# Two graph layers on eight cores: the mask row spread by TensorE, another order of the first products, a split of hop1 by tile, and a new table of places

## The chip, the cores and the metric

The kernel runs on the 8 NeuronCores of one Trainium2 chip. The 16 graphs of the batch are shared out two to a core, and no core speaks to another. The metric is the device time of the slowest core in microseconds (us), from the start to the end of one execution. The engines are named as in the profile: PE is TensorE (matrix products), PEld its loading of stationary operands, DVE is VectorE, ACT is ScalarE, POOL is GpSimd and SP is SyncE, which issues every transfer here.

## What is computed

For each graph there are x (512 nodes by 256 features), a 0/1 adjacency adj (512 by 512) and a node mask. Cut to what matters, with one graph in mind:

```
qkv = x @ W_qkv                                  # 8 heads of 64
dots = q @ k.T / 8, masked by nodemask rows and columns
attn = 0.33 * softmax(dots) + 0.33 * adj + 0.33 * exp(-adj)   # all masked
x = layernorm(x + concat(attn @ v) @ W_out + b_out)
Xw = x @ Wv + bv
e = leaky_relu(Xw @ aw[:256] (by sender) + Xw @ aw[256:] (by receiver) + ab)
T = adj * exp(e), each row divided by its sum
H = sum over k of (T^k x) @ Wk[k] + bk[k], k = 0, 1, 2
out = layernorm(x + relu(H))
```

## The kernel before, in words

**Split products.** Most fp32 products are made from three products of fp32r operands. A tile is split into a high part, which ACT writes as a rounded copy (L931, names ending in _hi), and a low part, which DVE (L1128) or POOL (L506, L509, L523) writes as the difference (_lo). PE then makes hi-hi, hi-lo and lo-hi and sums them in a PSUM bank (split_product, L613 to L621). So between a product and the next product made from it stand one ACT and one DVE instruction.

**Attention of one graph.** Rows are cut into four tiles of 128 and the heads go in pairs, which gives 32 units (8 heads by 4 tiles). For each unit PE makes the score (score_pair, L796, two units at once, six products), DVE adds the column mask, scales by the row mask and takes the negated maximum (negated_scores, L1086), ACT takes the exponent and the row's sum (exponent, L1004), DVE inverts the sum (L1102), ACT or POOL scales the probabilities (scale_probs: ACT L1016 for even units, POOL L1310 for odd ones), PE transposes the four blocks (turn, L815), DVE adds the edge term and writes the turned tile (take_turned, L1104), and PE weighs the values by halves of a head pair (weigh, L823, 16 products).

**The masks at the start.** SP loads a column form of the mask (mask_col_u8, L577) and, for each graph, the mask row broadcast over 128 partitions (load_mask, L539). At place "masks" DVE casts the columns (L1140), waits for the broadcast row, and writes column_bias (L1076) and row_neg_scale (L1082). ACT writes mask_pair from mask_in at "pair_masks" (L948), four instructions a graph.

**Layer 1 of one graph.** hop0 is x1 @ W0 with two score columns; source_score turns one of them (L774); edge_score, alpha_exp, alpha_mult, alpha_split and alpha_low write the unnormalised T and its split (edge_hi, edge_lo). hop12 gives x1 @ W1 and x1 @ W2; diffuse2 multiplies T by x1 @ W2, DVE divides by the row sums and adds x1 @ W1 (hop1, L1230 to L1238); hop1_split splits that; diffuse1 multiplies T by it; DVE sums, applies the relu, adds x1 and takes statistics (L1243, L1249, L1252); moments1 and normalize1 end a tile, and SP stores each tile of the last graph by itself. The last diffusions are written by diffuse_rows (L676): diffuse2 goes by sender (all four receivers for sender 0, then sender 1 and so on), diffuse1 by receiver. hop1_split comes as two pieces of two tiles.

**What sets the order.** Nothing is scheduled by dependence. A core runs four plans one after the other: BEFORE (first weights and first products), FIRST (graph 1's attention), SECOND (graph 2's attention beside graph 1's layer 1) and LAST (the end of graph 2). Each plan has 32 slots. Tables of numbers (lines 35 to 128) give every job, side job and part of a unit a place in slots; Plan (L157) sorts them once for PE (matrix) and once for the others, where a job's reader stands at its place plus a lag. ACT, DVE and POOL walk the same sorted list, each taking its own part, strictly in order. Five PSUM banks go round as a ring among scores and jobs (follow, L195). Semaphores (Signal, L219) hold an instruction until its inputs are there. EARLY transposes of the identity and keep_clock products fill PE at places where it would stand idle (AHEAD of them behind BEFORE, AFTER_OUT and AFTER_DIFFUSE in LAST).

## Time and profile before

| | us |
|---|---|
| median of the 3 runs shown | 210.97 |
| the lowest of them | 210.65 |
| the profiled execution's own time | 210.84 |
| its slowest core's span (core 2) | 209.1 |
| spans of the eight cores | 206.4 to 209.1 |

The span runs from the first to the last instruction of a core; the execution's own time holds 1.7 us more around it. The profile was taken on all cores, and the views below are of core 2 where no other is named.

### The profile page before, as it was taken

How to read it: one execution, taken by the hardware profiler on the slowest of the kernel's cores; microseconds unless marked ns; L12 is line 12 of the kernel's file. 1: busy time of each engine (PE TensorE's matmuls, PEld its weight loads, DVE VectorE, ACT ScalarE, POOL GpSimd, SP SyncE). 2: the span in 40 equal slices, each digit the busy share in tenths (PEclk: the TensorE clock that was granted, in tenths of full speed). 3: DMA queues.
4: the chain of work that ended last, by engine and by line, in shares of the span. 5: the costliest groups of instructions: out<-in, count | busy, mean ns of one | idle time of the engine just before them, and what ended most of it. 6: DMA issues, size and time to landing. Idle time of an engine off the chain costs nothing.

```text
span 209.1 us, 3940 instructions; the slowest of 8 cores (206.4 to 209.1 us)
## 1 busy us (share of the span) xinstructions
PE 191.0 (91%) x1302; PEld 150.8 (72%) x1302; DVE 164.0 (78%) x533; ACT 130.0 (62%) x286; POOL 101.0 (48%) x96
## 2 busy tenths in 40 slices
PE   7387999999999999999999999989999899899670
PEld 7365687866766777669876778756889699788670
DVE  0334889999989897979998999999556589993593
ACT  3227999678978797738567674798930223491412
POOL 1007785746427438561654537289960103293123
PEclk9958999999999999999999999999999999999696
DMA  4793954021000000000000030000000000000032
GB/s 118 247 321 91 282 128 148 2 49 54 0 5 0 0 0 3 0 2 6 0 0 3 0 102 0 3 0 0 3 0 0 5 0 0 3 2 0 0 103 100
DMA packets 8852, 9.30 MB, mean 44 GB/s; under 512 B 1536, under 2 KB 7552, under 8 KB 8832
## 3 DMA queue, kind: packets, MB, share of 16 engines
q1 hardware_dynamic: 8832, 9.05, 14.8%
q8 instruction: 11, 0.18, 0.3%
q14 instruction: 9, 0.07, 0.1%
HBM read 8.00 MB, written 1.05 MB: 43 GB/s over the span
## 4 chain that ended last, share of the span: by engine, by line
PE 79%; DVE 8%; ACT 4%; issue 3%; DMA 3%; SPq 1%; POOL 0%; POOLq 0%; DVEq 0%
PE turned_bank L820 14%; PE job_bank L618 13%; PE out_bank L843 13%; PE job_bank L620 11%; PE job_bank L619 11%; PE job_bank L810 10%; DMA mask_in<-in_nodemask_dram 3%; PE job_bank L672 1%; PE job_bank L673 1%; PE job_bank L674 1%; ACT k_hi L931 1%; ACT probs L1008 1%; ACT mask_pair L948 1%; PE turned_bank L843 1%; DVE hop L1236 1%
## 5 line engine op out<-in xcount | busy, mean ns | idle before, releaser
L1310 POOL TENSOR_SCALAR probs<-probs,row_inv 128x512 f32<-128x512 f32 x32 | 50.8, 1588 | 31.0 <-DVE row_inv L1102 31.0
L1093 DVE CUSTOM_DVE_ANT_0 probs<-job_bank,column_bias,row_neg_scale 128x512 f32<-128x512 f32 x64 | 47.1, 747 | 1.6 <-issue 1.6
L1008 ACT ACTIVATE probs<-probs,exp_bias 128x512 f32<-128x512 f32 x64 | 45.5, 713 | 2.4 <-DVE exp_bias L1093 2.4
L1111 DVE TENSOR_TENSOR turned<-turned_bank,edge_sent 128x512 f32<-128x512 f32 x64 | 42.5, 681 | 3.5 <-PE turned_bank L820 2.3
L820 PE MATMUL turned_bank<-ident,probs 128*128 128x128 f32 x256 | 35.5, 277 | 0.1
L820 PEld LDWEIGHTS turned_bank<-ident,probs 128*128 128x128 f32 x256 | 28.6, 140 | 8.9 <-issue 6.3
L1016 ACT ACTIVATE probs<-probs,row_inv 128x512 f32<-128x512 f32 x32 | 22.9, 717 | 10.4 <-DVE row_inv L1102 10.3
L1291 POOL TENSOR_TENSOR rstd<-var,neg_half 128x1 f32<-128x1 f32 (+1 forms) x12 | 7.8, 651 | 35.9 <-DVE var L1122 35.9
L843 PE MATMUL out_bank<-turned,value 128*64 128x256 f32 x192 | 23.4, 385 | 0.8 <-DVE head_lo L1128 0.8
L618 PE MATMUL job_bank<-x_hi,wqk_hi 128*128 128x512 f32 x32 | 15.0, 467 | 4.3 <-DVE x_lo L1128 4.3
L843 PEld LDWEIGHTS out_bank<-turned,value 128*64 128x64 f32 x192 | 12.7, 136 | 8.5 <-issue 1.9
L810 PE MATMUL job_bank<-k_hi,q_hi 64*128 64x512 f32 x64 | 14.7, 453 | 1.2 <-DVE k_lo L1128 1.1
L518 POOL TENSOR_TENSOR edge<-edge,adjacent 128x512 f32<-128x512 f32 x8 | 11.0, 1385 | 7.9 <-ACT edge L968 7.9
L1332 POOL TENSOR_TENSOR edge_sent<-edge_sent,adjacent 128x512 f32<-128x512 f32 x8 | 10.5, 1313 | 7.9 <-ACT edge_sent L957 7.8
L620 PE MATMUL job_bank<-x_hi,wqk_lo 128*128 128x512 f32 x32 | 13.6, 425 | 0.0
L619 PE MATMUL job_bank<-x_lo,wqk_hi 128*128 128x512 f32 x32 | 13.6, 424 | 0.0
L618 PEld LDWEIGHTS job_bank<-x_hi,wqk_hi 128*128 128x128 f32 x32 | 6.5, 204 | 9.0 <-DVE x_lo L1128 4.7
L810 PE MATMUL job_bank<-k_lo,q_hi 64*128 64x512 f32 x64 | 12.8, 391 | 0.0
L810 PE MATMUL job_bank<-k_hi,q_lo 64*128 64x512 f32 x64 | 12.7, 389 | 0.0
L1008 ACT ACTIVATION_READ_ACCUMULATOR probs<-probs,exp_bias 128x1 f32 x64 | 12.2, 190 | 0.0
L506 POOL TENSOR_TENSOR wqk_lo<-adjacent,wqk_hi 128x512 fp32r<-128x512 f32 x3 | 3.8, 1284 | 15.6 <-ACT wqk_hi L871 15.6
L618 PE MATMUL job_bank<-w_hi,x_hi 128*128 128x512 f32 (+1 forms) x30 | 10.9, 363 | 0.1
(183 smaller groups left out, 470.6 us busy)
## 6 DMA issues: line engine op xcount, KB each, us to landing
adjacent<-in_adj_t_dram SPq DMA_DIRECT2D x4, 512.0 KB, 7.0
x_turned<-in_x_t_dram SPq DMA_DIRECT2D x4, 256.0 KB, 5.8
adjacent<-in_W_qk_dram SPq DMA_DIRECT2D x4, 256.0 KB, 6.3
mix<-in_x_dram SPq DMA_DIRECT2D x2, 512.0 KB, 3.9
edge<-in_W_v_dram SPq DMA_DIRECT2D x1, 512.0 KB, 8.1
hop<-in_L_gnn_W_out_dram SPq DMA_DIRECT2D x1, 512.0 KB, 13.1
out_dram<-y SPq DMA_DIRECT2D x1, 512.0 KB, 4.5
out_dram<-adjacent SPq DMA_DIRECT2D x4, 128.0 KB, 1.8
```

The lines of the kernel that those rows point to most:

```text
L518: queue.tensor_tensor(weights, weights, adjacent[s - 1][:, index, :], ALU.mult).then_inc(alpha_written[index].sem, 1)
L618: nc.tensor.matmul(dst, a_hi, b_hi, start=(n == 0), stop=False)
L619: nc.tensor.matmul(dst, a_hi, b_lo, start=False, stop=False)
L620: last = nc.tensor.matmul(dst, a_lo, b_hi, start=False, stop=(n == len(pairs) - 1))
L810: last = nc.tensor.matmul(banks[head][:, :], q[rows, pair % 2, cols], k[rows, pair % 2, :], start=(step == 0), stop=(step == 2))
L820: last = nc.tensor.transpose(turned_bank[u % 2][:, tile(j)], unit_probs(s - back, u)[:, tile(j)], ident[:, :])
L843: last = nc.tensor.matmul(dst[head * DH:(head + 1) * DH, cols], weights, turned[:, head, j, cols], start=(j == 0), stop=(j == NT - 1))
L1008: nc.scalar.activation(half, half, ACT.Exp, bias=exp_bias[:, u % STATS:u % STATS + 1], scale=-1.0, accum_out=row_sum[:, i:i + 1]).then_inc ...
L1016: nc.scalar.activation(half, half, ACT.Copy, scale=row_inv[:, i:i + 1]).then_inc(probs_written[u % 2].sem, 1)
L1093: nc.vector.tensor_tensor_reduce(out=unit_probs(s, u), in0=bank[plan.bank["score", u]][:, :], in1=column_bias[:, :], scale=row_neg_scale[: ...
L1111: nc.vector.tensor_tensor(turned[:, u % 2, :, i * P:(i + 1) * P], turned_bank[u % 2][:, :].rearrange("p (j i) -> p j i", j=NT), receivers( ...
L1310: nc.gpsimd.tensor_scalar(half, half, row_inv[:, i:i + 1], None, ALU.mult).then_inc(probs_written[u % 2].sem, 1)
```

## The change

It does six things.

- **Mask row.** mask_in is no longer loaded as a broadcast, and the column form is dropped. SP loads both graphs' masks as one row of 1024 bytes on one partition; ACT copies it to bf16 (mask_cast); PE multiplies a column of ones by each graph's row (2 products of 512 columns, into out_bank and turned_bank) and each tile of the row by ones (8 products of 2 columns, into mask_pairs). DVE reads mask_col and column_bias from PSUM, ACT copies both rows to mask_in.
- **First products.** The first key and query are made by first_product: both hi-hi products first, then the two with x_lo, then the two with the low weights, each with a wait of its own. The key now stands ahead of the query.
- **hop1 by tile.** The last graph's hop1_split is four pieces of one tile, and the last diffuse1 begins by sender: senders 0 and 1 for all four receivers, then senders 2 and 3 receiver by receiver.
- **Four scaling semaphores** instead of two: probs_written counts by unit modulo 4. Which engine scales which unit stays as it was.
- **POOL's scaling** is a tensor_tensor with row_inv broadcast over 512 columns instead of a tensor_scalar.
- **All tables of places** are new, EARLY goes from 26 to 40, and AHEAD from 2 to 6, into the ring's last bank.

The diff, cut to its core (of the tables one line stands for all):

```diff
-    (9.857, "query", 0, 1.934), (22.82, "key", 0, 3.548)]
+    (16.753, "key", 0, 3.331), (17.072, "mask_rows", 0, 3.172), (25.961, "query", 0, 0.04)]
...
-EARLY = 26
-AHEAD = 2
+EARLY = 40
+AHEAD = 6
...
-        probs_written = [every(f"probs_written{n}", UNITS // 2) for n in range(2)]
+        probs_written = [every(f"probs_written{n}", UNITS // NT) for n in range(NT)]
...
-                    sp.dma_start(mask_col_u8[:, :], mask_cols).then_inc(mask_cols_loaded, 16)
-                    load_mask(0)
+                    sp.dma_start(mask_row_u8[:, :], nodemask.rearrange("(a b) n -> a (b n)", a=1)).then_inc(mask_loaded, 16)
...
+            def first_product(dst, cols, plan, s):
+
+                pe.wait_ge(qkv_high[0], 1)
+                for t in range(KT):
+                    high_written.wait(pe, s, plan.split["x_split", t] + 1)
+                    nc.tensor.matmul(dst, wqk_hi[:, 0, t, cols], x_hi[:, t, :], start=(t == 0), stop=False)
+                for t in range(KT):
+                    split_written.wait(pe, s, plan.split["x_split", t] + 1)
+                    nc.tensor.matmul(dst, wqk_hi[:, 0, t, cols], x_lo[:, t, :], start=False, stop=False)
+                pe.wait_ge(qkv_split[0], 1)
+                for t in range(KT):
+                    last = nc.tensor.matmul(dst, wqk_lo[:, 0, t, cols], x_hi[:, t, :], start=False, stop=(t == KT - 1))
+                return last
...
+                by_sender = NT if name == "diffuse2" else NT // 2
+                order = [(i, j) for j in range(by_sender) for i in range(NT)]
+                order += [(i, j) for i in range(NT) for j in range(by_sender, NT)]
...
+            def mask_rows():
+
+                pe.wait_ge(mask_row_written, 1)
+                pe.wait_ge(mask_row_cast, 1)
+                for g in range(B):
+                    nc.tensor.matmul((out_bank, turned_bank[1])[g][:, :], ones_row[0:1, :], mask_row[0:1, g * N:(g + 1) * N],
+                                     start=True, stop=True)
+                for t in range(B * NT):
+                    last = nc.tensor.matmul(mask_pairs[:, t, :], mask_row[0:1, tile(t)], ones_row[0:1, 0:2],
+                                            start=True, stop=True)
+                last.then_inc(mask_rows_done, 1)
...
-                    hop1_written.wait(act, g, 2 * index + 2)
+                    hop1_written.wait(act, g, index + 1 if g == s else 2 * index + 2)
...
+                elif name == "mask_rows":
+                    act.wait_ge(mask_rows_done, 1)
+                    column_bias_written.wait(act, 0, 1)
+                    for g in range(B):
+                        nc.scalar.activation(mask_in[:, g, :], (out_bank, turned_bank[1])[g][:, :], ACT.Copy
+                                             ).then_inc(mask_in_written, 1)
...
-                nc.gpsimd.tensor_scalar(half, half, row_inv[:, i:i + 1], None, ALU.mult
-                                        ).then_inc(probs_written[u % 2].sem, 1)
+                nc.gpsimd.tensor_tensor(half, half, row_inv[:, i:i + 1].broadcast_to([P, N]), ALU.mult
+                                        ).then_inc(probs_written[u % NT].sem, 1)
```

**PE at the start.** Before, behind the transposes stand the first query and then the first key:

```order
L626 MATMUL turned_bank<-ident 128x128 x25
L618 MATMUL job_bank<-x_hi,wqk_hi 128x512 [waits qkv_split0,split_written]
L619 MATMUL job_bank<-x_lo,wqk_hi 128x512
L620 MATMUL job_bank<-x_hi,wqk_lo 128x512
L618 MATMUL job_bank<-x_hi,wqk_hi 128x512
L619 MATMUL job_bank<-x_lo,wqk_hi 128x512
```

After, the first key in its new order, the mask's products, and the first query:

```order
L629 MATMUL turned_bank<-ident 128x128 x39
L636 MATMUL job_bank<-x_hi,wqk_hi 128x512 [waits high_written,qkv_high0]
L636 MATMUL job_bank<-x_hi,wqk_hi 128x512 [waits high_written]
L639 MATMUL job_bank<-x_lo,wqk_hi 128x512 [waits split_written] x2
L642 MATMUL job_bank<-x_hi,wqk_lo 128x512 [waits qkv_split0]
L642 MATMUL job_bank<-x_hi,wqk_lo 128x512
L871 MATMUL out_bank<-mask_row,ones_row 128x512 [waits mask_row_cast,mask_row_written]
L871 MATMUL turned_bank<-mask_row,ones_row 128x512
L874 MATMUL turned_bank<-ones_row,mask_row 128x2 x8
L636 MATMUL job_bank<-x_hi,wqk_hi 128x512 [waits high_written,qkv_high0]
```

The wait for the low parts has moved from the first product to the third and the fifth; ten short products came in between key and query.

**ACT at the start, after.** Behind the two copies of x stand these rows (BEFORE, and the first of FIRST):

```order
L904 ACTIVATE wqk_hi<-adjacent 128x512 [waits qkv_loaded0]
L977 ACTIVATE mask_row<-mask_row_u 1x1024 [waits mask_loaded]
L904 ACTIVATE wqk_hi<-adjacent 128x512 [waits qkv_loaded1]
L964 ACTIVATE k_hi<-job_bank 128x512 [waits job_done]
L982 ACTIVATE mask_in<-out_bank 128x512 [waits column_bias_written,mask_rows_done]
L982 ACTIVATE mask_in<-turned_bank 128x512
L964 ACTIVATE q_hi<-job_bank 128x512 [waits job_done]
L999 ACTIVATE edge_sent<-adjacent 128x4x128 [waits adj_loaded00]
```

The copy of the mask row, the second weights' copy and the two mask_in copies now stand ahead of q_hi.

**PE at the last weighing (plan LAST).** Before, the weighing of the last half stands right behind the last turn:

```order
L820 MATMUL turned_bank<-ident,probs 128x128 [waits turned_written,probs_written1]
L820 MATMUL turned_bank<-ident,probs 128x128 x3
L843 MATMUL turned_bank<-turned,last_value 64x256 [waits turned_written]
L843 MATMUL turned_bank<-turned,last_value 64x256 x7
L618 MATMUL job_bank<-hop_hi,edge_hi 128x258 [waits split_written]
```

After, both halves of the last head pair stand behind the last turn:

```order
L839 MATMUL turned_bank<-ident,probs 128x128 [waits turned_written,probs_written3]
L839 MATMUL turned_bank<-ident,probs 128x128 x3
L862 MATMUL out_bank<-turned,last_value 64x256 [waits turned_written,value_kept,split_written]
L862 MATMUL out_bank<-turned,last_value 64x256 x7
L862 MATMUL turned_bank<-turned,last_value 64x256 [waits turned_written]
L862 MATMUL turned_bank<-turned,last_value 64x256 x7
```

The half that needs the last turned tile now has the other half between it and the turn.

## Rows read from the trace of the kernel before

**Rows 1.** The page: the chain that ended last, by engine
```profile
PE 79%; DVE 8%; ACT 4%; issue 3%; DMA 3%; SPq 1%; POOL 0%; POOLq 0%; DVEq 0%
```

**Rows 2.** Windows: length, busy (count) by engine, granted clock, DMA share, GB/s
```profile
10.00:15.00 5.00, 3.50 (x8) 2.81 (x9) 1.45 (x3) 0.53 (x2) 0.00 (x0) 0.58 1.07 360
...
50.00:70.00 20.00, 20.00 (x149) 14.11 (x146) 17.99 (x61) 16.38 (x38) 10.51 (x9) 1.00 0.00 1
```

**Rows 3.** Spans and granted clock of three cores
```profile
core 0: 208.9 us, clock 0.977
...
core 2: 209.1 us, clock 0.967
...
core 7: 208.6 us, clock 0.970
```

**Rows 4.** Timeline of the start, core 2: start us, us, engine, line, operation
```profile
1.42 5.81 PE L626 MATMUL turned_bank<-ident 128*128 128x128 f32 x26 [1.42 <-POOL ident L1283]
...
7.17 0.63 ACT L871 ACTIVATE wqk_hi<-adjacent 128x512 fp32r<-128x512 f32 x1 [2.74 <-DMA adjacent<-in_W_qk_dram]
...
8.89 0.43 DVE L1076 TENSOR_SCALAR column_bias<-mask_in 128x512 bf16<-128x512 uint8 x1 [1.34 <-DMA mask_in<-in_nodemask_dram]
...
11.50 0.80 PE L618 MATMUL job_bank<-x_hi,wqk_hi 128*128 128x512 f32 x1 [4.28 <-DVE x_lo L1128]
...
18.49 0.50 PE L810 MATMUL job_bank<-k_hi,q_hi 64*128 64x512 f32 x2 [1.08 <-DVE k_lo L1128]
```

**Rows 5.** The same view, core 0: its copy of the first weights
```profile
9.87 0.63 ACT L871 ACTIVATE wqk_hi<-adjacent 128x512 fp32r<-128x512 f32 x1 [5.31 <-DMA adjacent<-in_W_qk_dram]
```

**Rows 6.** Groups by line: busy, mean ns of one, idle before them
```profile
L1310 POOL TENSOR_SCALAR probs<-probs,row_inv 128x512 f32<-128x512 f32 x32 | 50.8, 1588 | 31.0 <-DVE row_inv L1102 31.0
...
L518 POOL TENSOR_TENSOR edge<-edge,adjacent 128x512 f32<-128x512 f32 x8 | 11.0, 1385 | 7.9 <-ACT edge L968 7.9
...
L1128 DVE TENSOR_TENSOR q_lo<-job_bank,q_hi 128x512 fp32r<-128x512 f32 x8 | 5.5, 685 | 3.8 <-ACT q_hi L931 3.8
...
L871 ACT ACTIVATE wv_hi<-edge 128x1024 fp32r<-128x1024 f32 x1 | 1.1, 1052 | 0.0
```

**Rows 7.** Chain of waits: start us, us, what; blocks of TensorE
```profile
24.53 2.11 ACT mask_pair L948 x4
...
28.12 1.10 PE turned_bank L820 x8
...
32.89 1.60 PE job_bank L810 x12
...
37.49 0.24 PE job_bank L620
...
87.07 0.89 PE job_bank L810 x6
```

**Rows 8.** Waits: us in total, times, longest us
```profile
PE job_bank L672 <- DVE hop_lo L1128: 2.4, 1, 2.4
...
PEld turned_bank L843 <- DVE turned L1111: 1.1, 1, 1.1
...
PEld out_bank L843 <- DVE head_lo L1128: 1.0, 1, 1.0
```

**Rows 9.** Core 7: issue of the load of Wv, and its landing after it
```profile
12.55 0.70 SPq L588 DMA_DIRECT2D last_value<-in_L_gnn_Wv_dram  x1
...
last_value<-in_L_gnn_Wv_dram SPq DMA_DIRECT2D x1, 256.0 KB, 13.6
```

**Rows 10.** Window of core 4: transposes of the identity only
```profile
4.70:5.80 1.10, 1.10 (x12) 1.00 0.95 80
```

**Rows 11.** Timeline of VectorE at the end, core 2
```profile
191.55 0.16 DVE L1230 TENSOR_SCALAR alpha_sum<-turned_bank 128x1 f32<-128x1 f32 x1 [3.14 <-PE turned_bank L674]
...
198.46 0.48 DVE L1243 SCALAR_TENSOR_TENSOR adjacent<-job_bank,alpha_inv,adjacent 128x256 f32<-128x256 f32 x1 [1.96 <-PE job_bank L674]
```

**Rows 12.** The same view, core 5
```profile
197.23 0.48 DVE L1243 SCALAR_TENSOR_TENSOR adjacent<-job_bank,alpha_inv,adjacent 128x256 f32<-128x256 f32 x1 [0.72 <-PE job_bank L674]
```

More of the change, by code:

```diff
@@ L35 @@
 BEFORE_JOBS = [
[L36 removed]
+    (16.753, "key", 0, 3.331), (17.072, "mask_rows", 0, 3.172), (25.961, "query", 0, 0.04)]
 BEFORE_SIDE = [
[L39 removed]
+    (1.261, "x_split", 0), (6.208, "x_split", 1), (9.114, "weights", 0), (9.144, "mask_cast", 0),
+    (13.268, "weights", 1)]
 FIRST_JOBS = [
[L42 removed]
@@ L116 @@
[L116 to L122 removed]
+    (0.248, "edge_sum", 0), (0.402, "edge_exp", 0), (0.75, "weights", 2), (0.76, "weights", 3),
@@ L180, in __init__ @@
         self.others = [item[1:] for item in others]
-        jobs = [item for item in self.matrix if item[0] not in ("score", "turn", "weigh")]
+        jobs = [item for item in self.matrix if item[0] not in NO_RING + ("score",)]
         self.order = {item: n for n, item in enumerate(jobs)}
@@ L1015, in scale_probs @@
                 inv_written.wait(act, s, u + 1, back=back)
-                nc.scalar.activation(half, half, ACT.Copy, scale=row_inv[:, i:i + 1]).then_inc(probs_written[u % 2].sem, 1)
+                nc.scalar.activation(half, half, ACT.Copy, scale=row_inv[:, i:i + 1]).then_inc(probs_written[u % NT].sem, 1)
             def step(s, plan):
```

225 lines of the change are left out of this document (116 added, 109 removed), and 39 rows, old and new, of tables (LAST_JOBS, LAST_SIDE).

## The prediction

> **What bounds the kernel now.** I read the chain that ended last, then the windows, then the start and the end in the timeline. The chain gives 79% to PE [rows 1], and the window from 50 to 70 us shows PE busy for all 20.00 us at the full granted clock [rows 2]. From the first score at 18.49 us [rows 4] to the last diffusions PE is never out of work for long: the waits that VectorE ends there are 1.0 us at a weighing for head_lo and 1.1 us at the last weighing for a turned tile [rows 8]. So every microsecond by which the first scores and turns come earlier is kept, if the other engines follow, and a step that is moved in the middle is worth only the wait it takes away. At the start PE stands 4.3 us before its first product at 11.50 [rows 4], because DVE sits in its queue on the broadcast mask row and runs column_bias only at 8.89 [rows 4]; x_lo and the low weights are queued behind it. By then the granted clock has fallen: 0.58 on average from 10 to 15 us [rows 2], that is mostly the lower of the two levels (1.2 of 2.4 GHz). At the end PE waits 2.4 us for hop_lo [rows 8].
>
> **The start.** I follow core 2, the slowest. The first weights' high part is ready at 7.80 (7.17 and 0.63) [rows 4]. The 26 transposes take 5.81 us, 0.22 each [rows 4]; on core 4 twelve of them take 1.10 us, 0.09 each, once the clock has risen [rows 10]. Fourteen more at 0.09 to 0.22 cost 1.3 to 3.1 us; I take 1.6, as the clock of this core must have risen by 7.2, so they end at 8.8 and the first product begins there. A 512-column product steps on by 0.24 us [rows 7]; six of them end the key at 10.2. x_lo and the low weights cost two or three DVE instructions of 0.69 [rows 6] and are ready by then, as nothing on DVE waits for a mask now. Then the path to the first score goes through ACT and DVE: k_hi 0.6 (the 0.63 of an ACT copy [rows 4]), k_lo 0.69 [rows 6], the cast of mask_col 0.2, column_bias from PSUM between the 0.43 that it takes from SBUF [rows 4] and the 0.69 of a DVE read of PSUM [rows 6] (I take 0.6), two mask_in copies 1.2, q_hi 0.6, q_lo 0.69, and 0.1 for semaphores: 4.7 us, so the first score stands at 14.9. PE needs less in that time: ten mask products (two of 0.24 and eight short ones; no row shows a product of 2 columns, so between nothing and 0.24 each, I take 0.06), 1.0 us; the query 1.4; six keep_clock products 0.7; the next key job 1.4: it ends at 14.7. That key job stood behind the first score before, so 1.4 us of PE's work are done early.
>
> ACT becomes the next bound. From q_hi's end at 14.1 to the first scaled unit it has: one edge exponent and two weight copies (three of 0.63), k_hi 0.6, mask_pair x4 2.11 [rows 7], the wide copy of W_v 1.05 [rows 6], q_hi 0.6, two units' exponents 1.5 and the scaling 0.7. That is 8.45 us, so turn 0 comes at 22.6. PE's own work to there ends at 21.5 (four pairs of scores at 0.8 to 0.9 [rows 7], two jobs of 1.4, steps between them), which leaves about 1.1 us of waiting. Turn 1 waits for POOL: two low parts of W_v, at 1.39 each by the nearest two-tensor row [rows 6], and the scaling, 1.4, behind W_v's copy at 20.5 give 24.7, and att_product (1.3 us of PE) lies in that time. Before, turn 0 began at 28.12 [rows 7] with the same work behind it, less one turn of 0.44. **The start is worth 28.1 + 0.4 - 24.7 = 3.8 us on core 2.** Below nothing it cannot be there unless a transfer is late.
>
> On other cores it is worth less. On core 0 the first weights' copy begins at 9.87 [rows 5] instead of 7.17, which leaves PE idle from 7.4 to 10.5, and I expect its clock to fall: then 12 products, the masks, the fillers and the key job at half speed end at 19.3, turn 1 at 27.8, and 2.1 us are won. On core 7 W_v's transpose lands at 12.55 + 13.6 = 26.15 [rows 9], and att_product, now ahead of turn 1, waits for it: turn 1 at 27.6, which leaves 0.5 us won.
>
> **The middle.** Scores now come in 25 runs on PE instead of 19. A run of two pairs takes 1.60, of one pair 0.89 [rows 7], so six more runs cost 6 x 0.18 = 1.1 us; runs of turns and weighings get fewer (39 to 34, 16 to 14), which gives back about as much. Of the two waits the last weighing's goes, since another half, 1.9 us, now stands between the last turn and it; head_split 1 stands further ahead of its weighing, so that wait should go too: 2.1 us, of which I take 1.8, as new places can bring small waits. The scaling on POOL: no row shows a broadcast operand. Two-tensor rows stand at 1385 ns, the present form at 1588 [rows 6]; I take 1.4 and keep 1.4 to 2.0. It costs nothing either way while POOL is idle for 31.0 us ahead of those 32 instructions [rows 6]. The Trainium skill, GPSIMD Engine Reference, sections Elementwise and Engine selection, says the opposite of these rows: a one-input operation is roughly at line rate (1.8 cycles an element), a two-input one is bound by the one read port (2.6), an estimated 0.3 us more for 512 elements; by it POOL would gain 11 us of work, still inside its idle time. The four semaphores cost nothing: POOL and ACT scale the same units in turn.
>
> **The end.** I count from the first alpha_sum, 191.55 [rows 11]. hop1 of tile 0 stands 0.9 later, its split can be written at 193.6 (after tile 1's three instructions), and PE begins at 193.7 instead of 195.5. Splits 2 and 3 come at 196.1 and 196.5, since each tile costs DVE 0.8 and each split 0.42; so the first tile of diffuse1 ends at 197.2, 5.7 us after the start. On core 5 it stands at 197.23 already [rows 12], with the same start: there DVE's three instructions a tile bound the rest, and nothing is won. On core 2 it stands at 198.46 [rows 11], because the clock fell in the 2.4 us wait [rows 8]; without that wait 1.2 us are won. Before d1 of the last tile DVE now has three moments instead of two, 0.3 us more, against one fewer earlier.
>
> **The sum.** Against the spans [rows 3]: core 2, 209.1 - 3.8 - 1.8 - 1.2 = 202.3; core 0, which lost no clock at its end, 208.9 - 2.1 - 1.8 = 205.0; core 7, 208.6 - 0.5 - 1.8 - 1.2 = 205.1. The slowest core decides: 205.1, and 1.7 us around the span give 206.8. The profiled execution's 210.84 is within 0.1 of the median 210.97, so I correct nothing.
>
> **Rivals.**
>
> *The clock stays low at the start.* For it: it fell on core 2 during 4.3 us of waiting [rows 2, 4], and the first product may again have to wait. The twelve products, the masks, the fillers and the key job then cost 5.1 us more than at the upper level, which takes the first score to 19.8 and leaves 0.3 us of the start. With the rest as above the slowest core is at 207.0 (core 0 with a later landing) and the time at 208.7. Against it: the clock rose on core 4 while nothing but transposes ran, and they close the gap now [rows 10]. The Trainium skill, TensorE: Matmul & The Clock Gate, section PE-mode transpose, says that transposes do not count as activity; by that rule the 40 warm nothing, and this rival holds on all cores. The row speaks against the rule.
>
> *The new places bring waits of their own.* The tables were moved everywhere, and ACT is full from 15 to 28 us. If the two waits stay and one more of their size comes, the time is 206.8 + 1.8 + 1.0 = 209.6.
>
> *All cores gain as core 2 does.* Where landings are even, the slowest core is at 203.3 and the time at 205.0.
>
> *Slower.* The broadcast scaling on POOL is dear. Up to the idle 31.0 us, 0.97 per unit [rows 6], it is hidden; from 1.59 + 0.97 = 2.56 us on POOL bounds each pair of units. Loss beyond that is 32 times the excess, and 0.27 us of it eats the whole gain of 4.2 and as much again: 215.5 at 2.8 us. The nearest rows, 1.39 and 1.59, are far below. A broadcast scalar also reads no second tile.
>
> **How the numbers follow.** Forecast 206.8 (205.9 to 207.9): 0.45. All cores gain: 0.2. Clock low: 0.17. New waits: 0.15. Slower: 0.03. The range reaches from 204.6 to 209.6. A measurement of this kernel tells about 2% from no change, here 4.2 us, so the line lies at 206.75, inside my own forecast: of its 0.45 a little under half is below, with the 0.2 that makes faster 0.41; slower 0.03; the same 0.56.
>
> **What would show it.** Right: the first score at 14 to 17 us on all cores, the clock of most cores at 1.0 from 8 us on, turn 1 near 24.7 on core 2, no wait over 0.5 us at the last weighing, the first L1284 of the last graph 5.7 us behind its first L1271 on every core, and POOL's scaling at 1.3 to 1.6 us. Wrong: a clock near 0.5 from 10 to 15 us; waits of PE for inv, probs or turned tiles between 25 and 190 us that add up to over 2 us; or a scaling over 2 us.

## The result, and the profile after

The changed kernel takes 203.51 us (median of 4 runs, 203.19 to 203.89) against 210.93 for the kernel before on the same chip: a ratio of 0.9652 [0.9628, 0.9677], 3.3 us below the forecast and 1.1 below its range. The profiled execution took 203.41 us. The medians in the table of experiments below hold every execution, and the ratios leave out the slow ones, in which some cores ran longer at a lower clock, so I reckon from the ratios (best had too few others for one).

I cut the span at two points that every core passes: PE's second turn (turn 1) and the first alpha_sum of the last graph. Where the timeline shows the two first turns as one row of eight transposes, as it does before the change, turn 1 is the fifth of them. From the timelines of PE and DVE, in us:

| core | turn 1, before / after | turn 1 to alpha_sum | alpha_sum to end | span |
|---|---|---|---|---|
| 0 | 29.98 / 24.23 | 162.90 / 160.83 | 15.98 / 16.34 | 208.9 / 201.4 |
| 2 | 28.62 / 24.32 | 162.93 / 160.84 | 17.57 / 16.34 | 209.1 / 201.5 |
| 5 | 28.67 / 24.10 | 162.89 / 160.90 | 16.05 / 16.23 | 207.6 / 201.2 |
| 7 | 28.14 / 23.46 | 162.91 / 160.84 | 17.51 / 16.23 | 208.6 / 200.5 |

The start gives 4.3 to 5.8 us on these four (3.2 on core 1, where it was shortest before), the middle 2.0 to 2.1 on every core, the end 1.1 to 1.3 where the clock fell before and a loss of 0.2 to 0.4 where it didn't. No core lags: the spread over eight cores was 2.7 us and is 1.5.

Spans and clock of cores 0, 2, 3 (the slowest) and 7, to set against [rows 3]:

```profile
core 0: 201.4 us, clock 0.992
...
core 2: 201.5 us, clock 0.989
core 3: 201.7 us, clock 0.992
...
core 7: 200.5 us, clock 0.988
```

Windows of core 2, columns as in [rows 2]. From 10 to 15 us PE is busy for 4.83 us instead of 3.50 and the granted clock is 1.00 instead of 0.58; the middle was full before and is full now:

```profile
10.00:15.00 5.00, 4.83 (x33) 3.82 (x33) 2.13 (x5) 3.50 (x8) 1.69 (x2) 1.00 1.01 331
50.00:70.00 20.00, 20.00 (x148) 13.61 (x148) 19.25 (x63) 18.45 (x41) 6.00 (x6) 1.00 0.01 1
```

Timeline of the start on core 2, for [rows 4]. The transposes end at 8.2 (ends are modelled and overlap the next start) and the first product, at 7.98, follows them with no idle time noted; the first score stands at 14.22 instead of 18.49. The wait of 4.28 us has gone:

```profile
1.42 6.81 PE L629 MATMUL turned_bank<-ident 128*128 128x128 f32 x40 [1.42 <-POOL ident L1325]
...
5.78 0.63 ACT L904 ACTIVATE wqk_hi<-adjacent 128x512 fp32r<-128x512 f32 x1 [0.54 <-DMA adjacent<-in_W_qk_dram]
...
7.98 0.71 PE L636 MATMUL job_bank<-x_hi,wqk_hi 128*128 128x512 f32 x2
...
10.98 0.68 DVE L1117 TENSOR_SCALAR column_bias<-out_bank 128x512 bf16<-128x512 f32 x1
...
14.22 0.49 PE L829 MATMUL job_bank<-k_hi,q_hi 64*128 64x512 f32 x2 [0.17 <-DVE q_lo L1169]
...
24.32 0.64 PE L839 MATMUL turned_bank<-ident,probs 128*128 128x128 f32 x4
```

POOL's scaling in the groups, for [rows 6]: 1076 ns instead of 1588, with more idle time ahead of it:

```profile
L1354 POOL TENSOR_TENSOR probs<-probs,row_inv 128x512 f32<-128x512 f32 x32 | 34.4, 1076 | 40.3 <-DVE row_inv L1143 40.3
```

PE's waits on core 2, for [rows 8]: neither head_lo nor the last turned tile costs 1 us any more, and hop_lo has come down from 2.4 to 0.5:

```profile
PE job_bank L621 <- DVE k_lo L1169: 0.7, 1, 0.7
...
PEld out_bank L862 <- DVE turned L1152: 0.7, 2, 0.4
...
PE job_bank L689 <- DVE hop_lo L1169: 0.5, 1, 0.5
```

VectorE at the end of core 2, for [rows 11]: 5.99 us from the first alpha_sum to the first L1284 (was 6.91, and 5.67 on core 5):

```profile
185.16 0.16 DVE L1271 TENSOR_SCALAR alpha_sum<-job_bank 128x1 f32<-128x1 f32 x1 [1.87 <-PE job_bank L691]
...
191.15 0.48 DVE L1284 SCALAR_TENSOR_TENSOR adjacent<-job_bank,alpha_inv,adjacent 128x256 f32<-128x256 f32 x1 [1.18 <-PE job_bank L691]
```

### The profile page after: what moved, and what is told of

Read it like the earlier page. It is cut to its first block, busy times and chain, and to the rows that moved or that the text cites. A ratio compares the mean times of both kernels' runs of the same rounds, so it can differ in the third digit from the quotient of the medians.

```text
span 201.7 us, 4007 instructions; the slowest of 8 cores (200.2 to 201.7 us)
## 1 busy us (share of the span) xinstructions
PE 189.4 (94%) x1330; PEld 149.3 (74%) x1330; DVE 167.3 (83%) x535; ACT 133.2 (66%) x291; POOL 83.5 (41%) x97
## 3 DMA queue, kind: packets, MB, share of 16 engines
q1 hardware_dynamic: 8402, 8.92, 14.1%
HBM read 7.87 MB, written 1.05 MB: 44 GB/s over the span
## 4 chain that ended last, share of the span: by engine, by line
PE 80%; DVE 10%; issue 4%; ACT 3%; POOL 1%; POOLq 0%; DVEq 0%; ACTq 0%
PE turned_bank L839 14%; PE out_bank L862 13%; PE job_bank L829 12%; PE job_bank L621 10%; PE job_bank L623 9%; PE job_bank L622 9%; PE turned_bank L629 4%; PE job_bank L689 1%; DVE turned L1152 1%; ACT mask_pair L990 1%; PE job_bank L691 1%; PE job_bank L690 1%; PE job_bank L744 1%; DVE k_lo L1169 1%; DVE edge_sent L1194 1%
## 5 line engine op out<-in xcount | busy, mean ns | idle before, releaser
L1354 POOL TENSOR_TENSOR probs<-probs,row_inv 128x512 f32<-128x512 f32 x32 | 34.3, 1074 | 40.5 <-DVE row_inv L1143 40.4
L1152 DVE TENSOR_TENSOR turned<-turned_bank,edge_sent 128x512 f32<-128x512 f32 x64 | 41.5, 682 | 6.3 <-PE turned_bank L839 6.0
L839 PE MATMUL turned_bank<-ident,probs 128*128 128x128 f32 x256 | 34.6, 277 | 0.0
L1058 ACT ACTIVATE probs<-probs,row_inv 128x512 f32<-128x512 f32 x32 | 22.9, 716 | 5.0 <-DVE row_inv L1143 4.9
L1335 POOL TENSOR_TENSOR rstd<-var,neg_half 128x1 f32<-128x1 f32 (+1 forms) x12 | 7.1, 595 | 41.9 <-DVE var L1163 41.8
L862 PEld LDWEIGHTS out_bank<-turned,value 128*64 128x64 f32 x192 | 12.7, 136 | 8.2 <-issue 2.1
L829 PE MATMUL job_bank<-k_hi,q_hi 64*128 64x512 f32 x64 | 15.4, 475 | 1.3 <-DVE edge L1238 0.5
L621 PE MATMUL job_bank<-x_hi,wqk_hi 128*128 128x512 f32 x28 | 12.1, 431 | 0.7 <-DVE k_lo L1169 0.7
L829 PEld LDWEIGHTS job_bank<-k_hi,q_hi 64*128 64x128 f32 x64 | 6.1, 183 | 8.6 <-issue 4.8
L623 PE MATMUL job_bank<-x_hi,wqk_lo 128*128 128x512 f32 x28 | 11.1, 395 | 0.0
L622 PE MATMUL job_bank<-x_lo,wqk_hi 128*128 128x512 f32 x28 | 11.0, 394 | 0.0
L623 PE MATMUL job_bank<-w_hi,x_lo 128*128 128x512 f32 (+1 forms) x30 | 10.3, 343 | 0.0
```

Of the source, the lines that this page charges most:

```text
L621: nc.tensor.matmul(dst, a_hi, b_hi, start=(n == 0), stop=False)
L622: nc.tensor.matmul(dst, a_hi, b_lo, start=False, stop=False)
L623: last = nc.tensor.matmul(dst, a_lo, b_hi, start=False, stop=(n == len(pairs) - 1))
L829: last = nc.tensor.matmul(banks[head][:, :], q[rows, pair % 2, cols], k[rows, pair % 2, :], start=(step == 0), stop=(step == 2))
L839: last = nc.tensor.transpose(turned_bank[u % 2][:, tile(j)], unit_probs(s - back, u)[:, tile(j)], ident[:, :])
L862: last = nc.tensor.matmul(dst[head * DH:(head + 1) * DH, cols], weights, turned[:, head, j, cols], start=(j == 0), stop=(j == NT - 1))
```

## The experiments

| run | median us | ratio to before |
|---|---|---|
| changed kernel | 203.51 | 0.9652 [0.9628, 0.9677] |
| masks_late | 210.46 | 0.9972 [0.9945, 0.9999] |
| early26 | 202.94 | 0.9623 [0.9591, 0.9655] |
| low_first | 203.43 | 0.9642 [0.9624, 0.9660] |
| ahead2 | 203.25 | 0.9630 [0.9614, 0.9646] |
| pool_scalar | 203.28 | 0.9635 [0.9619, 0.9651] |
| lean | 206.26 | 0.9753 [0.9713, 0.9793] |
| row_broadcast | 209.80 | 0.9925 [0.9897, 0.9952] |
| plain_64k | 203.33 | 0.9641 [0.9617, 0.9666] |
| broadcast_behind | 203.36 | 0.9643 [0.9619, 0.9667] |
| broadcast_constants_late | 214.88 | 1.0171 [1.0130, 1.0211] |
| constants_mid | 207.99 | 0.9861 [0.9826, 0.9895] |
| best | lowest 210.71 | none |
| best2 | 206.33 | 0.9779 [0.9749, 0.9809] |
| old_places | 208.49 | 0.9874 [0.9841, 0.9907] |
| old_places_receiver | 206.74 | 0.9814 [0.9776, 0.9852] |
| old_places_weigh | 210.16 | 0.9979 [0.9960, 0.9998] |
| old_places_broadcast | 211.23 | 1.0005 [0.9978, 1.0032] |
| by_receiver | 204.04 | 0.9659 [0.9631, 0.9687] |

0.01 of ratio is 2.1 us.

### Parts of the start, one at a time

**masks_late** is the kernel before with DVE's mask work behind x_lo.

```diff
-    (4.178, "masks", 0), (5.752, "x_split", 0), (6.661, "weights", 0), (9.248, "x_split", 1), (13.953, ...
+    (5.752, "x_split", 0), (6.661, "weights", 0), (9.248, "x_split", 1), (12.5, "masks", 0), (13.953, ...
```

> The kernel before with one number changed: DVE's place for the masks goes from ahead of the two x_lo and the low weights to behind them. The transfers, the 26 transposes and everything else stay. Theory (DVE's queue and the idle of PE behind it made the start of before slow, and made it differ between cores): first product at 8 to 9.5 us instead of 11.5, first score about 1.5 to 2.5 us earlier, the clock does not fall at the start on most cores; median 208 to 209 (2 to 3 us won) and spans of the cores nearer together than 206.4 to 209.1. Rival (the late landing of the weights and of W_v transposed on single cores decides the slowest core): core 0 and core 7 stay at 208 to 209 us of span, and the time stays within 0.7 us of before.

The first product came at 7.1 to 10.1 us and the first score at 12.7 to 17.7, but the spans were 202.5 to 208.6 and the time only 0.6 us shorter (0.0 to 1.2 by the interval). One core of the profile (core 7) kept all of it: clock up from 4.2 us on, span 202.5. The others lost it again, with clock falls somewhere between 8 and 28 us. On core 5 PE waited 3.0 us before its first product and 3.2 us before the first score (for k_lo), and it ended last:

```profile
core 5: 208.6 us, clock 0.968
...
core 7: 202.5 us, clock 0.991
```

Early products without cover move the idle time; they don't remove it. The theory falls as to the size.

**early26**, **low_first**, **ahead2** and **pool_scalar** are the changed kernel with one part back each; **lean** has all four back.

```diff
-EARLY = 40
+EARLY = 26
...
-AHEAD = 6
+AHEAD = 2
...
-                nc.gpsimd.tensor_tensor(half, half, row_inv[:, i:i + 1].broadcast_to([P, N]), ALU.mult
+                nc.gpsimd.tensor_scalar(half, half, row_inv[:, i:i + 1], None, ALU.mult
```

low_first, with hi-hi, hi-lo and lo-hi of one tile after the other:

```diff
+                pe.wait_ge(qkv_split[0], 1)
+                for t in range(KT):
+                    split_written.wait(pe, s, plan.split["x_split", t] + 1)
...
-                for t in range(KT):
-                    split_written.wait(pe, s, plan.split["x_split", t] + 1)
...
-                pe.wait_ge(qkv_split[0], 1)
```

> The changed kernel with 26 transposes of the identity ahead of the first product instead of 40. Theory (the other fourteen close the gap and keep the clock up): they end near 7.4 us, PE stands idle 1 us or less until the weights' copy (7.3 us) as nothing on DVE blocks any more; the clock stays up on most cores, so the time is within 0.5 us of the changed kernel, perhaps 0.5 lower as the first product begins up to 1.3 us earlier. Rival (the fourteen carry the start): the clock falls again from 8 to 15 us on several cores and the time is 2 to 4 us longer.

> The changed kernel with the first key and query made tile by tile (hi-hi, hi-lo, lo-hi), so that the first product waits for the low weights and x_lo as before. Theory: the low weights are ready about 0.7 us behind the high ones (one DVE instruction), so the first product begins 0 to 0.8 us later, the clock stays up, and the time is 0 to 0.6 us longer. Rival (hi-hi first is what keeps PE's clock through the start): the clock falls from 8 to 15 us on several cores and 2 us or more are lost.

> The changed kernel with 2 filler products behind the first query instead of 6. Theory (with the first products begun by 8.7 us the clock is up and the short gap ahead of the first score, 1.5 us more without them, does not bring it down): within 0.4 us of the changed kernel. Rival (the fillers hold the clock between the query and the first score): on several cores the clock falls between 12 and 22 us, and the time is 1.5 to 4 us longer.

> The changed kernel with POOL's scaling as a tensor_scalar with a scalar for each partition, as before; the four semaphores stay. Theory (POOL is never what PE waits for): each of the 32 takes 1.57 instead of 1.04 us, POOL is busy 17 us longer in its idle time, and the time is within 0.4 us of the changed kernel. Rival (the new places were found with the faster instruction and lean on it): PE waits for probs at the turns of odd units, 0.1 to 0.5 us each at 32 places, and the time is 2 us or more longer.

> The changed kernel with four of its parts taken back at once: 26 transposes, 2 fillers behind the query, the first products tile by tile with the low parts, POOL's scaling as tensor_scalar. Left are the mask row by TensorE, the new tables, the last diffusion and the semaphores. Theory (none of the four carries the gain, alone or together): within 0.7 us of the changed kernel, 202.6 to 204.0. Rival (each covers for the others, as fillers and early products both hold the clock): the clock falls at 8 to 15 us on several cores and the time is 205.5 or more.

Each alone is worth nothing that these runs can measure: the interval of each overlaps the changed kernel's. Taken back together they cost 2.1 us (0.9753 against 0.9652), more than the theory allowed: they cover for one another. In lean the first product comes as early as in the changed kernel (8.17 on core 3), but PE stood idle ahead of it and the clock fell. Core 3 of lean, PE's first product in the timeline and the window around it, and last the same window of core 3 in the changed kernel:

```profile
8.17 0.80 PE L636 MATMUL job_bank<-x_hi,wqk_hi 128*128 128x512 f32 x1 [2.13 <-DVE wqk_lo L519]
```

```profile
5.00:11.50 6.50, 4.37 (x18) 2.82 (x17) 1.17 (x2) 2.46 (x4) 1.28 (x1) 0.74 0.98 289
```

```profile
5.00:11.50 6.50, 6.50 (x43) 5.64 (x42) 1.77 (x3) 2.69 (x4) 1.30 (x1) 1.00 0.94 296
```

That happened on cores 1, 3 and 4 of lean, on core 3 of early26, and on none in the changed kernel's profile. The fourteen transposes carry no work and put the first score back by 0.9 us (mean 14.5 against 13.5 on the other seven cores of early26); they insure the core whose weights are somewhat late. Against a landing of 9.4 us they don't: the clock fell under 40 transposes too (core 6 of by_receiver, core 5 of broadcast_behind).

The order of the first products looks like such an insurance as well, though only one pair of cores shows it. Core 1 of low_first and core 7 of row_broadcast have 40 transposes and begin the copy of the first weights at 8.41 and 8.36 us. Hi-hi first lets PE wait 1.15 us, and the clock stays up; tile by tile it waits 2.46 us for the low weights, and the clock is at its lower level for nearly 6 us. Turn 1 stands at 29.3 us on the first and at 24.8 on the second. The first product and the window from 11 to 17 us, of low_first and then of row_broadcast:

```profile
9.82 0.50 PE L636 MATMUL job_bank<-x_hi,wqk_hi 128*128 128x512 f32 x1 [2.46 <-DVE wqk_lo L519]
...
11.00:17.00 6.00, 6.00 (x26) 4.25 (x25) 1.93 (x5) 2.91 (x6) 0.97 (x2) 0.51 0.81 260
```

```profile
9.05 0.73 PE L641 MATMUL job_bank<-x_hi,wqk_hi 128*128 128x512 f32 x2 [1.15 <-ACT wqk_hi L909]
...
11.00:17.00 6.00, 5.79 (x40) 4.18 (x37) 2.81 (x9) 4.51 (x10) 3.21 (x3) 1.00 1.04 261
```

pool_scalar has POOL at 1601 ns for each scaling again, and the same time: the scaling is hidden.

### The broadcast transfer

**row_broadcast** is the changed kernel with the old broadcast load issued at its old place, into a tile that nothing reads; **plain_64k** loads as many bytes from 128 different rows there; **broadcast_behind** issues the broadcast behind b_out.

```diff
+                    sp.dma_start(mask_spare[:, :], nodemask[bass.ds(0, 1)].broadcast_to([P, N])
+                                 ).then_inc(spare_loaded, 16)
...
+                    sp.dma_start(mask_spare[:, :], adj_t_dram[0, 0:P, 0:P]
             load_adj(0)
```

> The changed kernel with one more transfer: the mask row of the first graph, broadcast over 128 partitions into a tile that nothing reads, issued behind the first weights where the kernel before has its own. Theory (the gain of the changed kernel on its late cores comes from transfers too: the broadcast row stood ahead of the next weights): the second to fourth parts of W_qk land 0.7 to 2.5 us later (8.5 to 11 instead of 7.6 to 8.7), W_v and its transpose 1 to 3 us later on some cores, q of the second pair and turn 0 follow, and the slowest core loses 1 to 2.5 us: 204.5 to 206. Rival (landings are not what the first turns wait for; only DVE's wait for the row cost time): within 0.4 us of the changed kernel.

> The run row_broadcast with another source for the idle transfer: 64 KB as well, in 128 rows of 512 bytes, but each partition reads its own row of adj instead of all the same one. Theory (it is the extra packets and bytes in the queue at this place, not that they read one address): the second part of W_qk lands at 9.1 to 10.1 as with the broadcast, hop_constants' transfers at 19 to 20 us on several cores, median 206.5 to 210. Rival (128 reads of one row of 512 bytes are what is slow): within 1 us of the changed kernel, 203 to 204.5.

> The run row_broadcast with the idle broadcast issued behind the last of the first transfers (b_out) instead of behind the first weights. Theory (only what it stands ahead of counts): no landing that a first step waits for moves, median within 0.5 us of the changed kernel, 203.0 to 204.0. Rival (the broadcast disturbs all transfers in flight wherever it stands): 205 or more.

The idle broadcast takes back 5.8 us of the 7.3, over twice what its theory had. The same bytes from different rows take back nothing, nor does the broadcast at a later place: the theory of packets and bytes falls, and the place counts. The column form of the mask and the second graph's row were not put back; the landings below leave little for them, as those of row_broadcast are within 0.5 us of before on average. Mean landings of the eight profiled cores, in us from the span's start:

| | 2nd W_qk | W_v | bk | W_v transposed (latest core) |
|---|---|---|---|---|
| before | 9.7 | 16.4 | 18.4 | 22.4 (26.2) |
| changed | 8.1 | 14.9 | 16.1 | 19.7 (22.9) |
| row_broadcast | 9.5 | 16.6 | 18.9 | 22.0 (24.6) |
| plain_64k | 8.9 | 15.5 | 17.0 | 20.3 (22.2) |
| broadcast_behind | 8.3 | 15.2 | 16.3 | 19.6 (22.3) |

bk, the three biases, is itself a broadcast load; it lands 0.9 to 1.7 us behind W_v in the changed kernel and up to 3.8 us behind it in row_broadcast. Why 64 KB issued some 4 us earlier do that is open. The windows show where the time goes: from 6 to 9 us the DMA engines are busy for 0.74 of the time on average over the cores and move 196 GB/s, against 1.00 and 276 in the changed kernel, 0.93 and 254 in plain_64k, 0.99 and 284 in broadcast_behind, and 0.70 and 170 before. So behind the early broadcast they stand partly idle. Core 5 of row_broadcast, then of plain_64k (the last two columns):

```profile
6.00:9.00 3.00, 3.00 (x25) 2.81 (x24) 0.69 (x1) 1.58 (x2) 0.00 (x0) 1.00 0.59 163
```

```profile
6.00:9.00 3.00, 2.84 (x22) 2.48 (x21) 1.05 (x2) 1.58 (x3) 0.00 (x0) 1.00 0.91 226
```

What the late bk does to the cores is in the trace of core 4 (the timeline of DVE and PE, then a window):

```profile
20.31 1.05 DVE L1096 TENSOR_TENSOR bk_sum<-mix 128x256 f32<-128x256 f32 x1 [1.37 <-DMA mix<-in_L_gnn_bk_dram]
21.39 1.37 DVE L1098 TENSOR_TENSOR bk_sum<-bk_sum,mix 128x256 f32<-128x256 f32 x1
...
24.34 0.50 PE L834 MATMUL job_bank<-k_hi,q_hi 64*128 64x512 f32 x2 [3.32 <-DVE q_lo L1174]
```

```profile
25.10:31.80 6.70, 6.70 (x28) 5.96 (x27) 4.04 (x13) 2.61 (x6) 2.56 (x3) 0.50 0.89 234
```

DVE stands in its queue at hop_constants for bk, and q_lo stands behind it; PE waits 3.3 us for q_lo, and the clock is at its lower level for the next 6.7 us. Core 4 ends at 207.3, core 2, whose bk landed at 17.0, at 200.9. DVE waits 1.4 us for bk, and the two sums, which now run beside wv_lo on POOL, then take 2.4 us. In the changed kernel core 4 does the same sums at once, in 0.9 us:

```profile
18.04 0.41 DVE L1091 TENSOR_TENSOR bk_sum<-mix 128x256 f32<-128x256 f32 x1
18.48 0.43 DVE L1093 TENSOR_TENSOR bk_sum<-bk_sum,mix 128x256 f32<-128x256 f32 x1
```

**broadcast_constants_late** and **constants_mid** are row_broadcast with hop_constants later; **best** and **best2** are the changed kernel with the same two places and 30 transposes.

```diff
-    (3.239, "weights", 4), (3.264, "hop_constants", 0),
+    (3.239, "weights", 4), (14.113, "hop_constants", 0),
...
+    (3.239, "weights", 4), (6.6, "hop_constants", 0),
```

> The run row_broadcast once more (the changed kernel with the broadcast mask row as a transfer that nothing reads), with one number changed: hop_constants, at which DVE stands in its queue for the small transfers behind W_v, goes from place 3.264 to 14.113 of the first graph, where the tables of before had it. Theory (the broadcast pushes those transfers from about 16.5 to 19 or 20 us; DVE waits for them ahead of q_lo of the second pair, PE runs dry for 3 us and its clock falls at 24 to 26 us): the fall goes on most cores, turn 0 is back at 22.5 to 23.5, mean span of the cores 201.5 to 202.5 instead of 204.4, median 203.7 to 205. Rival (the later landing of W_v transposed, ahead of turn 1, or of the second W_qk part costs as much): the median stays over 207.

> The changed kernel with two numbers changed: hop_constants at place 14.113 instead of 3.264, and 30 transposes instead of 40. Theory (both take slack out of the start without a new risk): transposes end at 6.7 to 7.6, first score 13.2 to 14.3, mean span 200.4 to 200.8 instead of 201.1, median 202.6 to 203.2. Rival (the slowest core is set by a late first weight or a clock that falls once on one of eight cores, and fewer transposes make that more frequent): 203.5 or more, with the spans of the cores wider apart than in the changed kernel.

> The run row_broadcast with hop_constants at place 6.6 of the first graph: behind the first take of a turned tile, some 4 us later on DVE than in the changed kernel, but early enough that x is loaded before POOL needs it for add_bias (what place 14.113 had broken: POOL stood there, and a turn waited 6.5 us for its probs). Theory: the clock's fall at 24 to 26 us goes on most cores, the first turns are back at 22 to 23 us and nothing new waits: mean span 201.3 to 202.3 instead of 204.4, median 203.5 to 204.8. Rival (other late landings, W_v transposed above all, cost as much): median over 206.5.

> The changed kernel with 30 transposes instead of 40 and hop_constants at place 6.6 instead of 3.264. Theory: first score 13.2 to 14.3, no fall of the clock while DVE waits for the small transfers, mean span 200.3 to 200.8, median 202.4 to 203.1. Rival (one late core of eight decides, and nothing of this changes it): 203.3 or more.

With hop_constants late, turn 0 is back at 21.8 to 22.8 us on all cores, against 22.1 to 25.4 in row_broadcast: the wait was DVE's, as thought. The total got worse by a wait that the edit itself made. The biases lie in mix, so x is loaded only when they are summed, and POOL stands at add_bias for x. Core 2 of best, PE's and POOL's waits:

```profile
PE turned_bank L839 <- POOL probs L1354: 6.5, 1, 6.5
...
POOL mix L1346 <- DMA mix<-in_x_dram: 10.5, 1, 10.5
```

So best is no better than 210.71 us, though it has no broadcast. constants_mid avoids this wait and wins back 1.4 us of 5.8, less than its theory had. The next late transfer stands behind: on core 1 att_product, in PE's queue ahead of turn 1, waits for W_v transposed:

```profile
25.53 1.64 PE L774 MATMUL job_bank<-edge,last_value 128*128 128x2 f32 x8 [3.08 <-DMA last_value<-in_L_gnn_Wv_dram]
```

best2, without any broadcast, is 2.7 us slower than the changed kernel: place 6.6 puts the sums where DVE has no slack and POOL is scaling; bk_sum takes 1.22 us there, PE waits 1.6 and 1.0 us for DVE near 29 and 31 us, and on five cores the clock falls at 30 to 32 us. No better version came of this. early26 is the lowest measured, not told apart from the changed kernel.

### The places

**old_places** is the changed kernel with the tables of before from FIRST on; **old_places_receiver** has diffuse1 by receiver as well, **old_places_broadcast** the idle broadcast, **old_places_weigh** one number, (36.265, 7) changed to (36.57, 7).

```diff
-                by_sender = NT if name == "diffuse2" else NT // 2
+                by_sender = NT if name == "diffuse2" else 0
```

> The changed kernel with the tables of places of before from the first graph on (FIRST, SECOND, LAST, the units and the weighings; the four pieces of hop1_split stand in pairs at the two old places). Mask row, order of the first products, 40 and 6, the scaling, the semaphores and the code of the last diffusion stay changed. Theory (the start gives about 4 us, the new places in the middle 2, the end 1): 205.0 to 206.5. Rival (the start alone carries the gain, the places nothing): within 0.6 us of the changed kernel, 203.5 to 204.1. Rival (the places carry most): over 207.5.

> The run old_places with the last diffuse1 wholly by receiver, so that from the first turn on only the scaling differs from before. Theory (by sender, with pieces that come late, 24 products stand ahead of the first finished tile): first L1283 of the last graph 5.7 instead of 7.5 us behind its first alpha_sum, mean span 1.5 us shorter than in old_places (204.3), but the clock falls in the wait on a third to a half of the cores, which costs those 1.4 us: median 206.8 to 207.8. Rival (the order of the products is worth nothing there as DVE bounds the end): within 0.5 us of old_places, 208.5.

> The run old_places with the broadcast mask row back as a transfer that nothing reads, at the place it had before. Theory (the new tables have hop_constants at 3.264, where its transfers decide; the old ones have it at 14.113 and att_product behind the first scores as well): the broadcast costs 0 to 2 us here instead of 6, median 208.5 to 210.5. Rival (the broadcast costs its 6 us with either tables, since every landing behind it is later): 213 or more.

> The run old_places with one number changed: the weighing of the last half goes behind the last late_diffuse2 (12 products), as something had to stand between it and the last turn. Theory (every wait taken from PE in the middle is kept whole): the wait of 1.04 us at 159.3 goes, the first alpha_sum of the last graph stands 1.0 us earlier behind turn 1 (162.4 instead of 163.4 us), median 207.4 to 207.7. Rival (the next reader, head_half and the output product, comes as much later, and PE waits there): under 0.4 us won.

old_places has turn 1 at 23.7 to 25.1 us, the changed kernel at 23.1 to 24.5, so the tables give next to nothing up to there. From turn 1 to alpha_sum it takes 163.4 us on every core against 160.8: 2.6 us. The rest of its 4.7 is in the end: pieces of hop1_split that come late, with 24 products of two senders ahead of the first finished tile, put that tile 7.5 us behind alpha_sum. By receiver it is 5.4, and the profiled spans are 203.1 to 204.2. So the old places cost 4.7 us with the new order of diffuse1 and 3.4 (0.9814 against 0.9652) with the order that suits them. The first is more than I had expected (208.3 us by the ratio, not 205.0 to 206.5), the second is not.

The broadcast costs old_places 2.8 us, under half of its price with the new tables, and gives a kernel as long as the one before. The other way round, with the broadcast there the new tables are worth 1.7 us (0.9925 against 1.0005), so the prices of the parts don't add up to the 7.3. The old tables have hop_constants at 14.1 and wait less on late transfers; the new ones are better and more easily upset. Both theories of that run missed.

old_places_weigh was 2.2 us slower. The late_diffuse2 that I put in front took turned_bank out of the ring, which is free only when the same turned tile is read, so the wait stayed (0.78 us of PE at 159.7 on core 2, where old_places waits 0.88), and x1_transpose behind it waited 1.06 for ACT. It tests nothing about waits taken away.

### The end

**by_receiver** is the changed kernel with the edit of old_places_receiver.

> The changed kernel with the last diffuse1 wholly by receiver, as before; hop1_split stays in four pieces of one tile. Theory: the first receiver's twelve products wait for all four pieces, so PE stands 2 to 2.5 us and the first L1284 of the last graph comes 1 to 2 us later; DVE's chain of three instructions a tile then has less slack: 1 to 1.5 us slower than the changed kernel (204.5 to 205.0). Rival (DVE's three instructions a tile bound the end anyway, as core 5 of before suggested): within 0.4 us.

The time cannot be told from the changed kernel's, so the 1 to 1.5 us of the theory did not come. The profile shows two effects against each other. On core 0 the first finished tile comes 5.53 us behind alpha_sum (5.99 by sender) and the end 16.06; on cores 5 and 7 PE's waits for the pieces let the clock fall, and the end takes 17.4 and 17.6. Core 0's first alpha_sum and first L1284, and core 5's window of the fall:

```profile
185.07 0.16 DVE L1271 TENSOR_SCALAR alpha_sum<-job_bank 128x1 f32<-128x1 f32 x1 [1.87 <-PE job_bank L691]
...
190.60 0.48 DVE L1284 SCALAR_TENSOR_TENSOR adjacent<-job_bank,alpha_inv,adjacent 128x256 f32<-128x256 f32 x1 [0.72 <-PE job_bank L691]
```

```profile
188.75:192.15 3.40, 3.40 (x17) 3.32 (x17) 1.57 (x4) 0.27 (x1) 0.00 (x0) 0.50 0.44 154
```

## Why the prediction was wrong

**The step that failed** is the last of the sum: "core 0 … 205.0; core 7 … 205.1. The slowest core decides". For core 2 I had 202.3, and it measured 201.5. The 2.8 us above core 2 came from two landings of the profiled execution, taken over as if they belonged to the cores. They don't: over 71 executions of the kernel before, measured beside the experiments (three more, over 229 us, left out), the mean span is 207.8 us on core 0 and 207.8 on core 7, 207.6 to 207.9 on all eight, and each core was the slowest in 5 to 17 of them. Core 0 measured 201.4 after the change and core 7 200.5, where I had 205.0 and 205.1.

- Core 0's first weights, 9.87 [rows 5]. Over the 160 cores of the twenty profiled executions the first W_qk landed later than 8.3 us on five, five cores in five runs. So it looks like a draw. When it falls, it costs more than I priced: with landings of 9.39 and 9.43, turn 1 stands at 29.6 us on core 6 of by_receiver and core 5 of broadcast_behind, where I had 27.8 for 9.87, and they ended at 208.0 and 206.8 (1.3 us of the first is a clock fall at its end). Fifteen of the twenty executions have none.
- Core 7's W_v transposed, 26.15 [rows 9]. That one is moved by the change, since the broadcast stood ahead of it. I had priced the removed transfer at DVE's wait for it and at nothing for the queue behind it; row_broadcast measures 5.8 us for the transfer alone with the new tables, old_places_broadcast 2.8 with the old. The mechanism I named, att_product waiting ahead of turn 1, is real (3.08 us on core 1 of constants_mid); on the slowest-landing core of the changed kernel it is 0.37 us.

The rival "all cores gain as core 2 does" was the right case, at 205.0; it had 0.2. It was 1.5 us high too: its 203.3 for the slowest core stands 1.0 above core 2's own 202.3 with no row behind it, and core 2's terms were 0.8 short, 0.5 at the start and 0.3 in the middle.

**Start, 3.8 us on core 2: measured 4.3.** The steps held: first product at 8.0 (8.8), first score at 14.2 (14.9), turn 0 at 22.0 (22.6), turn 1 at 24.3 (24.7). But what carries it was mispriced. masks_late shows that freeing DVE's queue in the kernel before is worth 0.6 us by itself; the transfer (row_broadcast) and the cover (lean) are needed too. The sign "first score at 14 to 17 us on all cores" was missed downwards on core 4, 13.6. The 0.09 us for a warm transpose was read wrong: a window also counts instructions that only reach into it, and the step from one to the next is 0.11.

**Clock.** Right: up on all cores from 4.6 to 7.5 us on, while only transposes ran (there their step falls from 0.21 to 0.11 us), and at 1.00 from 10 to 15. Core 3 of lean, whose PE stood idle for 2.13 us behind its transposes, lost it. The rise goes against the Trainium skill, TensorE: Matmul & The Clock Gate, section PE-mode transpose, by which transposes don't count as the other products do.

**Middle, 1.8 us: measured 2.1,** 2.6 by old_places, which has a wait of 0.42 us for a turned tile at 30 us that the kernel before has not. The two waits are 0.8 and 0.9 us on PE itself; the 1.0 and 1.1 of [rows 8] are of PEld, whose loads run ahead. A third wait, 0.68 us of PE for node_scores, went too, and I had not counted it.

**POOL's scaling, 1.4 us (kept 1.4 to 2.0): measured 1.08,** below both ends. The nearest rows read a whole second tile, and I took the price from them although I wrote that a broadcast operand reads none. That it costs nothing either way is shown by pool_scalar. Its 1601 ns against 1076 again go against the Trainium skill, GPSIMD Engine Reference, section Engine selection, by which the one-input form is the fast one; the 1.8 cycles that I gave for it in the prediction stand in the section Elementwise as the best case of a tight loop. The semaphores were not tested alone.

**End, 1.2 us where the clock had fallen: measured 1.23 and 1.28** on cores 2 and 7; 5.99 us to the first tile where I had 5.7. On cores 0 and 5, where I had nothing, 0.2 to 0.4 were lost: the order by sender delays the first tile.

The other rivals did not come: no new wait of PE is over 0.8 us (the longest is for k_lo at 16 to 17 us, 0.74 to 0.77), and the clock stayed up. The line between faster and the same lay at 206.75; I gave faster 0.41 because of the two late cores.

## What to carry to other kernels

Where the slowest of eight cores sets the time, ask of each late core whether its lateness belongs to the core, to the program or to chance; only the second is in the forecast, and a changed transfer changes it. Price a removed transfer by what stands behind it in the queue, not only by who waits for it. Before a place in an engine's queue is moved, list what that place guards beyond its own result: a tile it frees, a transfer that waits for it.

## What the hardware showed that I had not expected

A broadcast read costs more than its bytes: 64 KB read 128 times from one row, issued at 2.6 us, put the second W_qk 1.4 us later on average and cost 5.8 us in the end (2.8 with the old tables); 64 KB from 128 rows cost 0.8 and nothing. It takes both, the one row and the place: issued behind b_out, the broadcast cost nothing.

An operation of DVE with two operands in SBUF can be held up by POOL: score_const, one column wide, took 0.96 us while POOL's scaling ran for 1.04 beside it (core 3 of the changed kernel, DVE then POOL):

```profile
29.04 0.96 DVE L1236 TENSOR_TENSOR score_const<-score_const,edge 128x1 f32<-128x1 f32 x1
...
28.95 1.04 POOL L1354 TENSOR_TENSOR probs<-probs,row_inv 128x512 f32<-128x512 f32 x1
```

In best2 it took 0.16 when POOL had ended. bk_sum took 0.41 alone and 1.05 to 1.37 beside wv_lo on POOL. The Trainium skill, SBUF — State Buffer, section SBUF: two separate sides, has the two engines take a shared pair of ports in turn, each for a whole instruction; the two rows above agree, as both end at 30.0. With the scaling as tensor_scalar it is not so clear: in pool_scalar, core 3, score_const took 0.62 us and ended at 29.00, while POOL's instruction ran on to 29.87:

```profile
28.38 0.62 DVE L1236 TENSOR_TENSOR score_const<-score_const,edge 128x1 f32<-128x1 f32 x1
...
28.31 1.56 POOL L1354 TENSOR_SCALAR probs<-probs,row_inv 128x512 f32<-128x512 f32 x1
```
